# Moving the q, k, v, beta projection into the recurrent scan of a delta-rule attention layer

## The chip, the cores and the metric

The kernel runs on one NeuronCore of a Trainium2 chip. TensorE multiplies matrices into PSUM, VectorE and ScalarE do arithmetic on SBUF and PSUM, GpSimd (POOL) does arithmetic on SBUF, and SyncE (SP) issues most of the DMAs. Each engine works through its own instructions in program order, and semaphores tie the engines together. The metric is the device time of one execution in microseconds, as the median of several runs. All tiles that matter here are float32.

## The reference, cut to what matters

The first half of the layer is computed over 8 sequences of 1024 steps with 256 features. The second half, a mixture of experts over the 8192 tokens, is not touched by the change.

```python
normed = (x - mu) * lax.rsqrt(var + LN_EPS) * ln_g + ln_b
proj = normed @ w_qkvb + b_qkvb                 # 256 -> 1024
q, k, v, beta_pre = jnp.split(proj, 4, axis=-1)
beta = jax.nn.sigmoid(beta_pre)
q, k, v, beta = (heads(q), heads(k), heads(v), heads(beta))   # 16 heads of 16
k = k / jnp.maximum(jnp.linalg.norm(k, axis=-1, keepdims=True), NORM_EPS)
def step(S, inp):
    q_t, k_t, v_t, beta_t = inp
    retrieval = jnp.einsum('bhij,bhj->bhi', S, k_t)
    S = S + jnp.einsum('bhi,bhj->bhij', beta_t * (v_t - retrieval), k_t)
    o_t = jnp.einsum('bhij,bhj->bhi', S, q_t)
    return (S, o_t)
_, out_t = lax.scan(step, S0, (q, k, v, beta))
return x + scan_out @ w_out + b_out
```

Sequence times head gives 8 x 16 = 128 independent lanes, one for each partition. Each has a 16 x 16 state S.

## The kernel before

The program is a series of blocks that follow one another, each closed by a barrier over all engines.

`moments` loads all of x (8 DMAs of 1 MB on SP, then the weights in pieces with 64-byte rows) and takes the row statistics of 64 tiles of 128 tokens on VectorE. `project` normalizes a tile, transposes it on TensorE (L282), lets ScalarE apply gain and offset (L264), multiplies by the weights (L293, two products of 128x512 for each of 128 outputs), adds the bias on VectorE while it empties PSUM (L241), and writes the result to `lanes_dram` (L219).

`scan` then reads `lanes_dram` back with one lane in each partition. It goes through 16 windows of 64 steps, and each window is 16 blocks of 4 steps. The functions of one block n, with b its place in the window and h one half of the state rows:

- VectorE: `retrieve(h)` multiplies S (PSUM) by the keys (L791), `reduce(h)` sums that to `diff` in PSUM (L801), `apply_x(h)` and `sum_x(h)` multiply by the 4x4 matrix X and sum to U in SBUF (L809, L821), and `expand(h)` makes the outer products of U with the keys (L828), where the keys are a copy in PSUM. The order is retrieve 0, reduce 0, retrieve 1, apply 0, reduce 1, sum 0, a free place (`free(1)`), expand 0, apply 1, sum 1, expand 1.
- TensorE: `update(n)` adds the outer products to S, first half 0, then half 1 (L556). `outputs` gathers what the outputs need (L563): 10 pieces after an even block, 6 + 4 after an odd one. `turn_back` is one transpose after an even block (L586). In blocks 6 to 8 `sum_g` and in blocks 9 to 13 `sum_h` sum the products of key pairs for the next window (L594, L603).
- ScalarE: `copy_state` copies S to SBUF (L481) once VectorE's retrieve has read it, and `update(n)` waits for that. `put_v`, `copy_keys`, `copy_turned`, `evacuate` follow, and in block 8 `copy_g`, which waits for the end of `sum_g`.
- GpSimd: multiplies the state by the queries (L713) and U by KQ (L722), forms the pair products (L653) and solves for X of the next window (L672 to L702).

VectorE's work for the next window's keys (squares, norm, scaling) lies in blocks 3 and 4. Windows 2 to 13 run on VectorE as the body of a loop over pairs of windows; windows 0, 1, 14 and 15 are written out.

`attn_out`, `route` and `experts` follow the scan.

## Time and profile before

| | |
|---|---|
| median of 3 runs | 2551.22 us (2551.13 to 2563.01) |
| the profiled execution | 2551.9 us, span 2550.1 us |
| VectorE | busy 1722.7 us, 68% of the span |
| TensorE | busy 1851.8 us, 73% |
| GpSimd | busy 1408.1 us, 55% |
| ScalarE | busy 646.5 us, 25% |
| mean granted TensorE clock | 0.915 of full speed (full speed is 2.4 GHz, the lower level is 1.2 GHz) |

The shares are averages over stages with different limits, so they do not tell which engine bounds a stage. A VectorE row that starts before the row ahead of it ends is normal: an instruction that does not depend on the one ahead starts about 0.09 us before that one's end.

### The profile page before, as it was taken

Reading aid. Unit: us, or ns where it says so; the run is one execution under the profiler, and the core shown is the slowest. Engines: PE = TensorE matmul, PEld = TensorE weight load, DVE = VectorE, ACT = ScalarE, POOL = GpSimd, SP = SyncE. Lnnn points to the kernel's source line nnn. Section 1 sums busy time; section 2 is a strip of 40 time slices with the busy share of each in tenths; the row PEclk is TensorE's granted clock in tenths of the full one; section 3 lists DMA queues with packets and bytes.
Section 4 is the critical chain, followed back from the end, with each engine's and each line's share of the span. In section 5 each row is a group of like instructions: output and inputs, shape, how many; then the busy total and the mean of one; then the engine's idle time right before and its main releaser. Section 6 shows DMA issues by size and latency. Waiting matters only on the chain. (4 is left out here: it accounts for less than half of the span.)

```text
span 2550.1 us, 38198 instructions
## 1 busy us (share of the span) xinstructions
PE 1851.8 (73%) x11078; PEld 1498.6 (59%) x11078; DVE 1722.7 (68%) x3964; ACT 646.5 (25%) x1751; POOL 1408.1 (55%) x1162
## 2 busy tenths in 40 slices
PE   0999657777777787777777777775768895567665
PEld 0444347666766776667676666765545552556664
DVE  4444359999899899899999899995545545322221
ACT  0100122333232223223232322322333321122221
POOL 0000068777877877787788678764500000666675
PEclk9999869999999989998999999998889998788787
DMA  6667600011001001100100110003522224577673
GB/s 156 129 143 146 170 5 34 10 42 41 22 20 41 33 8 41 42 21 21 42 33 8 42 41 33 9 9 98 172 65 74 83 79 153 141 168 169 164 170 76
DMA packets 295937, 188.34 MB, mean 74 GB/s; under 512 B 198320, under 2 KB 285488, under 8 KB 293680
## 3 DMA queue, kind: packets, MB, share of 16 engines
q1 hardware_dynamic: 281520, 164.44, 23.0%
q0 software_dynamic: 14336, 23.08, 5.1%
q14 instruction: 62, 0.51, 0.1%
q8 instruction: 19, 0.31, 0.1%
HBM read 115.87 MB, written 71.61 MB: 74 GB/s over the span
## 5 line engine op out<-in xcount | busy, mean ns | idle before, releaser
L556 PE MATMUL sc_S<-sc_outer,ident 128*128 128x128 f32 x4096 | 626.0, 302 | 367.4 <-DVE sc_outer L828 340.3
L556 PEld LDWEIGHTS sc_S<-sc_outer,ident 128*128 128x128 f32 x4096 | 535.2, 205 | 465.5 <-issue 383.6
L713 POOL TENSOR_TENSOR sc_sqp<-sc_Sc,sc_lanes 128x1024 f32<-128x1024 f32 x256 | 518.5, 2025 | 297.9 <-ACT sc_Sc L481 289.0
L481 ACT COPY sc_Sc<-sc_S 128x128 f32<-128x128 f32 x512 | 192.9, 383 | 917.1 <-DVE sc_prod L791 916.8
L801 DVE TENSOR_REDUCE sc_diff<-sc_prod 128x32 f32<-128x544 f32 x512 | 370.8, 724 | 25.0
L791 DVE TENSOR_TENSOR sc_prod<-sc_S,sc_lanes 128x512 f32<-128x512 f32 x512 | 351.2, 686 | 53.1 <-PE sc_S L556 26.4
L828 DVE TENSOR_TENSOR sc_outer<-sc_U,sc_keys 128x512 f32<-128x512 f32 x512 | 350.8, 685 | 18.3
L563 PE MATMUL sc_OT<-ident,sc_sqp 128*128 128x128 f32 x2048 | 282.7, 284 | 0.0
L563 PEld LDWEIGHTS sc_OT<-ident,sc_sqp 128*128 128x128 f32 x2048 | 250.7, 149 | 0.0
L293 PE MATMUL pj_pj<-pj_W,pj_nT 128*128 128x512 f32 x512 | 223.8, 595 | 0.0
L722 POOL TENSOR_TENSOR sc_uq<-sc_U,sc_KQ 128x256 f32<-128x256 f32 x256 | 194.9, 762 | 6.9 <-DVE sc_U L821 6.4
L241 DVE TENSOR_TENSOR pj_stage<-pj_pj,pj_bias 128x512 f32<-128x512 f32 x128 | 88.4, 691 | 131.1 <-PE pj_pj L293 131.1
L637 POOL MEMSET sc_zero<- 128x128 f32 x1 | 0.2, 205 | 304.0 <-POOLq L57 304.0
L809 DVE TENSOR_TENSOR sc_xprod<-sc_X,sc_diff 128x128 f32<-128x128 f32 x512 | 142.7, 279 | 36.7 <-POOL sc_X L702 36.7
L293 PEld LDWEIGHTS pj_pj<-pj_W,pj_nT 128*128 128x128 f32 x512 | 96.8, 191 | 116.2 <-issue 112.9
L1450 PEld LDWEIGHTS ex_gu<-ex_xT,ex_wgu 128*96 128x96 f32 x1024 | 154.4, 203 | 10.4 <-issue 1.7
L1450 PE MATMUL ex_gu<-ex_xT,ex_wgu 128*96 128x128 f32 x1024 | 156.8, 319 | 1.1 <-ACT ex_xT L1486 0.6
L1402 POOL MEMSET ex_zero<- 128x1 f32 x1 | 0.1, 98 | 281.4 <-POOLq L57 281.4
L821 DVE TENSOR_REDUCE sc_U<-sc_xprod 128x32 f32<-128x128 f32 x512 | 143.8, 281 | 8.8
L1524 DVE SCALAR_TENSOR_TENSOR ex_junk<-ex_vr,ex_goal,ex_tok 128x128 f32<-128x128 f32 x64 | 22.5, 351 | 168.5 <-DMA ex_vr<-counts_dram,ex_row_cur 168.4
L1437 PE MATMUL ex_tp<-ex_ident,ex_xg 128*128 128x128 f32 x128 | 31.3, 332 | 141.7 <-DMA ex_xg<-rows_dram,ex_tok_cur 141.6
L1375 POOL DMA_INDIRECT out_dram<-ex_yw,ex_tok_cur x64 | 104.2, 1628 | 37.0 <-issue 37.0
(159 smaller groups left out, 2739.7 us busy)
## 6 DMA issues: line engine op xcount, KB each, us to landing
lanes_dram<-pj_stage SPq DMA_DIRECT2D x64, 512.0 KB, 3.8
sc_lanes<-lanes_dram SPq DMA_DIRECT2D x16, 2048.0 KB, 7.6
ex_wgu<-in_L_ffn_w_gate_dram SPq DMA_DIRECT2D x64, 192.0 KB, 2.8
ex_wgu<-in_L_ffn_w_up_dram SPq DMA_DIRECT2D x64, 192.0 KB, 3.3
ex_wd<-in_L_ffn_w_down_dram SPq DMA_DIRECT2D x64, 192.0 KB, 3.9
rows_dram<-rt_rows SPq DMA_DIRECT2D x16, 640.0 KB, 3.3
x_sb<-in_L_attn_x_dram SPq DMA_DIRECT2D x8, 1024.0 KB, 11.9
scan_dram<-sc_ow SPq DMA_DIRECT2D x16, 512.0 KB, 3.5
```

The lines of the kernel that those rows point to most:

```text
L293: last = pe.matmul(pj[k % NP][:], nT[:, s, j, r * P:(r + 1) * P], W[:, j, half * GN:(half + 1) * GN], start=j == 0, stop=j == KC - 1)
L481: act.copy(Sc[:, i % RS, :, h * HI:(h + 1) * HI].rearrange("p j i -> p i j"), S[h][:, 0:HI * HD].rearrange("p (i j) -> p i j", j=HD)).then ...
L556: last = pe.matmul(S[h][:, 0:HI * HD].rearrange("p (i j) -> p i j", j=HD), m["ident"][:], outer[:, h, :, t, :], start=False, stop=t == MB ...
L563: return pe.matmul(OT[:, 0:P], piece.rearrange("p r t -> p (r t)"), m["ident"][:], start=start, stop=stop, is_transpose=True)
L713: pool.tensor_tensor(sqp[:, g, :, r].rearrange("p j (t i) -> p j t i", i=HD), Sc[:, b % RS].rearrange("p j (o i) -> p j o i", o=1) .broadc ...
L722: pool.tensor_tensor(uq[:, g, :, r].rearrange("p s (t i) -> p s t i", i=HD), U[:, b % R].rearrange("p i (s o) -> p s o i", o=1) .broadcast ...
L791: v.tensor_tensor(prod[:, b % 2, half[h], :, 0:HD], S[h][:, 0:HI * HD].rearrange("p (i o j) -> p i o j", o=1, j=HD) .broadcast_to([P, HI, ...
L801: v.tensor_reduce(diff[:, h], prod[:, b % 2, half[h]], AX.X, ALU.add, negate=True).then_inc(step[h], 1)
L809: v.tensor_tensor(xprod[:, h], X[:, s, b, half[h], :].rearrange("p i (a b) -> p i a b", b=MB), diff[:, h].rearrange("p i (o b) -> p i o b" ...
L821: v.tensor_reduce(U[:, b % R, half[h], :], xprod[:, h], AX.X, ALU.add).then_inc(u_ready, 1)
L828: v.tensor_tensor(outer[:, h], U[:, b % R, half[h], :].rearrange("p i (t o) -> p i t o", o=1) .broadcast_to([P, HI, MB, HD]), key_copy, AL ...
L1450: last = pe.matmul(gu[d][0:FH, g * 2 + f, :], WGU[:, r, g, k, f * FH:(f + 1) * FH], xT[:, d, k, :], start=k == 0, stop=k == KC - 1)
```

## The change

- `moments` and `project` go. A new block `front` loads x in the order of time, with the first 128 steps of all sequences on SP and the other seven chunks on ScalarE's queue, loads the weights with whole rows, and projects the first 128 steps, enough for windows 0 and 1. It still takes the statistics of all 64 tiles.
- The other 896 steps are projected inside the scan, during windows 0 to 13, each for the window two ahead. SP loads a chunk of x (`load_x`), ScalarE normalizes it (`normalize_x`), TensorE transposes it in blocks 5, 7, 9 and 11 (`turn_x`), ScalarE applies gain and offset (`copy_nT`), TensorE makes one 128x512 product in every block, so two for one output (`project`), VectorE empties PSUM and adds the bias in `free(1)` of every even block (`evacuate_lanes`), and SP writes to `lanes_dram` (`store_lanes`).
- To make room in PSUM for `pj`, the copies of the keys go: `expand` reads them from `lanes` in SBUF. U is summed into PSUM (`Up`, in the same bank as `diff`, two banks by turns), and ScalarE copies it to SBUF for GpSimd (`copy_u`), which therefore multiplies it one block later (`in_block`).
- TensorE's loop in the scan now has two windows in its body, and more windows are written out.

```diff
@@ front
+            def chunk(r): return x[:, r * P:(r + 1) * P, :].rearrange("b p d -> p b d")
+            sp.dma_start(xs[:, 0], chunk(0)).then_inc(x_in[0], 16)
+            sp.dma_start(W[:], w_qkvb.rearrange("(k p) f -> p k f", p=P)).then_inc(w_in, 16)
...
+            act.wait_ge(x_in[0], 16)
+            act.wait_ge(w_in, 64)
+            for r in range(1, BT):
+                act.dma_start(xs[:, r], chunk(r)).then_inc(x_in[part(r)], 16)
+            roots(0, 0, B)
+            act.wait_ge(chain, CHAIN)
+            for b in range(B):
+                act.activation(xh[:, b], xs[:, 0, b], ACT.Identity, ...).then_inc(xh_ready, 1)
+                if b % 2 == 1:
+                    act.wait_ge(tp_ready, g + 1)
+                    for k in range(KC):
+                        act.activation(nT[:, :, k, 2 * g:2 * g + 2, :]..., tp[g % 2][:, k]..., ACT.Identity, ...)
+            roots(1, B, TILES)
...
+            for q in range(GROUPS):          # 16, VectorE
+                v.wait_ge(pj_ready, q + 1)
+                v.tensor_tensor(stage[:, g, ...], pj[q % NP][:]..., by_head(bias[:], half), ALU.add).then_inc(staged, 1)
+                for k in range(4):
+                    if i < TILES:
+                        statistics(i)
+                        i += 1
+            norms(B, TILES, 1)
@@ scan, buffers
-        keys = [pb(f"keys{h}", [P, WIN // 2, HD]) for h in range(2)]
-        diff = pb("diff", [P, 2, HI, MB])
+        DU = [pb(f"DU{h}", [P, 512]) for h in range(2)]
+        pj = pb("pj", [P, GN])
+        diff = [d[:, 0:HD * MB].rearrange("p (h i t) -> p h i t", h=2, t=MB) for d in DU]
+        Up = [d[:, HD * MB:2 * HD * MB].rearrange("p (i t) -> p i t", t=MB) for d in DU]
@@ scan, ScalarE
+            def copy_u(n, i):
+                act.wait_ge(outer_ready[1], n + 2)
+                act.copy(U[:, i % R], Up[i % 2]).then_inc(uc_ready, 1)
...
             def window(...):
                 for i in range(NB):
+                    if i > 0 or later(n, 1):
+                        copy_u(n - 1, (i - 1) % NB)
                     copy_state(n, i)
...
+                    if i % 2 == 0 and 0 <= i - TURN_AT - 1 < B and turns:
+                        copy_nT(w + 1, 1 - s, (i - TURN_AT - 1) // 2)
+                    if 0 <= i - NORM_AT < B // 2 and s == 1 and normalizes:
+                        for j in range(2):
+                            normalize_x(p + 2, 2 * (i - NORM_AT) + j)
-                    if i == KEYS_AT and not last:
-                        copy_keys(w + 1, 1 - s, 0)
                     if i == G_COPY and not last:
                         copy_g(w + 1, 1 - s)
@@ scan, TensorE
+            def project(x, u, step):
+                q, k = step // 2, step % 2
+                if k == 0:
+                    pe.wait_ge(staged, x * 8 + (q + 1))
+                    pe.wait_ge(nT_ready, x * 8 + (2 * g + 3))
+                last = pe.matmul(pj[:], nT[:, u, k, ...], by_head(W[:, k], half), start=k == 0, stop=k == 1)
+                if k == 1:
+                    last.then_inc(pj_ready, 1)
...
                 for b in range(NB):
                     update(n)
                     if b % OB == 0 and later(n, 2 * OB):
                         turn_back(w * NO + (b // OB - 2))
                     if later(n, OB):
                         outputs(w * NO + (b // OB - 1), (b // OB + 1) % 2, b % OB)
+                    if b % 2 == 1 and 0 <= b - TURN_AT < B and turns:
+                        turn_x(1 - s, (b - TURN_AT) // 2)
+                    if b < NB - AHEAD and projects:
+                        project(w, s, b + AHEAD)
+                    if b >= NB - AHEAD and projects and goes_on:
+                        project(w + 1, 1 - s, b + AHEAD - NB)
                     if not last:
                         if 0 <= b - G_AT < G_PARTS:
                             sum_g(...)
@@ scan, GpSimd
                 for b in range(NB):
+                    if b > 0:
+                        in_block(n - 1, w, s, b - 1)
                     pool.wait_ge(Sc_ready, n * 2 + 3)
@@ scan, VectorE
+            def evacuate_lanes(x, q):
+                v.wait_ge(pj_ready, x * 8 + (q + 2))
+                if half == 0:
+                    v.wait_ge(lanes_out[g % 2], x * 64 + (32 * (g // 2) + 1))
+                v.tensor_tensor(stage[:, g % 2, ...], pj[:]..., by_head(bias[:], half), ALU.add).then_inc(staged, 1)
...
                     def free(k):
+                        if k == 1 and b % 2 == 0 and projects:
+                            evacuate_lanes(w, b // 2)
...
-                        v.tensor_reduce(U[:, b % R, half[h], :], xprod[:, h], AX.X, ALU.add).then_inc(u_ready, 1)
+                        v.tensor_reduce(Up[b % 2][:, half[h], :], xprod[:, h], AX.X, ALU.add).then_inc(u_ready, 1)
...
-                        v.tensor_tensor(outer[:, h], U[:, b % R, half[h], :]..., key_copy, ALU.mult)
+                        v.tensor_tensor(outer[:, h], Up[b % 2][:, half[h], :]..., key, ALU.mult)
```

How the instructions stand. TensorE in window 0, from the update of block 7 to that of block 9. Before:

```order
L556 MATMUL sc_S<-sc_outer,ident 128x128 x8
L563 MATMUL sc_OT<-ident,sc_sqp 128x128 x6
L563 MATMUL sc_OT<-ident,sc_uq 128x128 x4
L594 MATMUL sc_GH<-sc_gprod,ident 128x96 x5
L556 MATMUL sc_S<-sc_outer,ident 128x128 x8
L586 MATMUL sc_O<-ident,sc_oT 128x128
L563 MATMUL sc_OT<-ident,sc_sqp 128x128 x10
L594 MATMUL sc_GH<-sc_gprod,ident 128x96 x6
L556 MATMUL sc_S<-sc_outer,ident 128x128 x8
```

And now, at the same place:

```order
L580 MATMUL sc_S<-sc_outer,ident 128x128 x8
L587 MATMUL sc_OT<-ident,sc_sqp 128x128 x6
L587 MATMUL sc_OT<-ident,sc_uq 128x128 x4
L623 MATMUL sc_O<-ident,sc_xw 128x64 x4
L635 MATMUL sc_pj<-pj_W,pj_nT 128x512
L646 MATMUL sc_GH<-sc_gprod,ident 128x96 x5
L580 MATMUL sc_S<-sc_outer,ident 128x128 x8
L610 MATMUL sc_O<-ident,sc_oT 128x128
L587 MATMUL sc_OT<-ident,sc_sqp 128x128 x10
L635 MATMUL sc_pj<-pj_W,pj_nT 128x512
L646 MATMUL sc_GH<-sc_gprod,ident 128x96 x6
L580 MATMUL sc_S<-sc_outer,ident 128x128 x8
```

After the odd block the four transposes of x (L623) and one product (L635) stand behind the outputs and ahead of the sums; after the even block one product does.

VectorE in the first even block of the loop's body, from the first sum over X to the last expand. Before:

```order
L821 TENSOR_REDUCE sc_U<-sc_xprod 128x32
L828 TENSOR_TENSOR sc_outer<-sc_U,sc_keys 128x512
L809 TENSOR_TENSOR sc_xprod<-sc_X,sc_diff 128x128
L821 TENSOR_REDUCE sc_U<-sc_xprod 128x32
L828 TENSOR_TENSOR sc_outer<-sc_U,sc_keys 128x512
```

And now:

```order
L910 TENSOR_REDUCE sc_DU<-sc_xprod 128x32
L849 ISA
L851 ISA
L852 TENSOR_TENSOR sc_stage<-sc_pj,pj_bias 128x512
L915 TENSOR_TENSOR sc_outer<-sc_DU,sc_lanes 128x512
L901 TENSOR_TENSOR sc_xprod<-sc_X,sc_DU 128x128
L910 TENSOR_REDUCE sc_DU<-sc_xprod 128x32
L915 TENSOR_TENSOR sc_outer<-sc_DU,sc_lanes 128x512
```

The new row L852 stands between the sum and the expand that reads it. The ISA rows only set up values that its waits compare with.

ScalarE around `copy_g` of block 8, written-out window 1. Before:

```order
L492 COPY sc_oT<-sc_OT 128x128
L458 COPY sc_keys<-sc_lanes 128x512
L463 COPY sc_X<-sc_beta 128x256x4
L466 ACTIVATE sc_G<-sc_GH 128x96
L481 COPY sc_Sc<-sc_S 128x8x16 x2
```

And now:

```order
L509 COPY sc_oT<-sc_OT 128x128
L475 ACTIVATE pj_nT<-sc_O,pj_off,pj_gain 128x128 x2
L480 COPY sc_X<-sc_beta 128x256x4
L483 ACTIVATE sc_G<-sc_GH 128x96
L459 COPY sc_U<-sc_DU 128x64
L498 COPY sc_Sc<-sc_S 128x8x16 x2
```

The copy of U stands between the copy of G and the copy of the state of block 9, for which TensorE's next update waits.

## Rows read from the trace of the kernel before

**Rows 1.** Stages (us): busy time of PE, PEld, DVE, ACT, POOL; PEclk; DMA share; GB/s.

```profile
57.20:305.50 248.30, 237.41 (x640) 112.60 (x640) 108.06 (x192) 23.16 (x32) 0.00 (x0) 0.99 0.65 135
305.50:347.90 42.40, 12.03 (x68) 11.35 (x68) 7.94 (x11) 9.84 (x16) 25.93 (x22) 0.62 0.26 99
347.90:1755.20 1407.30, 1051.62 (x7705) 953.82 (x7705) 1290.17 (x2617) 411.06 (x1212) 1078.81 (x797) 0.95 0.08 27
```

**Rows 2.** Timeline of the loads and statistics: start, us, engine, line, instruction.

```profile
9.90 5.32 DVE L146 BATCH_NORM_STATS2 stats<-x_sb  x16 [8.94 <-DMA x_sb<-in_L_attn_x_dram]
28.28 5.33 DVE L146 BATCH_NORM_STATS2 stats<-x_sb  x16 [0.79 <-DMA x_sb<-in_L_attn_x_dram]
33.64 0.27 DVE L97 TENSOR_TENSOR mu<-stats 128x64 f32<-128x64 f32 x1
38.88 0.20 DVE L162 TENSOR_SCALAR rs<-r 128x64 f32<-128x64 f32 x1
53.03 0.51 SPq L183 DMA_DIRECT2D pj_off<-in_L_attn_ln_b_dram  x1
57.22 1.38 DVE L231 TENSOR_SCALAR pj_xh<-x_sb,r,shift 128x256 f32<-128x256 f32 x4 [18.14 <-DMA pj_off<-in_L_attn_ln_b_dram]
```

**Rows 3.** Groups by line of the projection: xcount | busy us, mean ns | idle before.

```profile
L293 PE MATMUL pj_pj<-pj_W,pj_nT 128*128 128x512 f32 x512 | 223.8, 595 | 0.0
L293 PEld LDWEIGHTS pj_pj<-pj_W,pj_nT 128*128 128x128 f32 x512 | 96.8, 191 | 116.2 <-issue 112.9 <-DVE pj_stage L241 3.3
L264 ACT ACTIVATE pj_nT<-pj_tp,pj_off,pj_gain 128x512 f32<-128x512 f32 x32 | 23.2, 774 | 211.1 <-PE pj_pj L293 185.8 <-PE pj_tp L282 25.4
```

**Rows 4.** Timeline from the last PSUM emptying of the projection to the scan's first load.

```profile
297.79 0.69 DVE L241 TENSOR_TENSOR pj_stage<-pj_pj,pj_bias 128x512 f32<-128x512 f32 x1 [1.02 <-PE pj_pj L293]
...
305.55 7.91 SPq L410 DMA_DIRECT2D sc_lanes<-lanes_dram  x2
```

**Rows 5.** Timeline ahead of the first block of the scan.

```profile
318.79 0.30 ACT L486 ACTIVATE sc_prod<-sc_lanes 128x64 f32<-128x64 f32 x1
...
324.90 6.22 PE L594 MATMUL sc_GH<-sc_gprod,ident 128*128 128x96 f32 x32 [17.40 <-POOL sc_gprod L653]
```

**Rows 6.** Timeline of block 8 of a window in the loop, VectorE and the weight loads.

```profile
743.97 0.69 DVE L791 TENSOR_TENSOR sc_prod<-sc_S,sc_lanes 128x512 f32<-128x512 f32 x1
745.55 0.47 PEld L563 LDWEIGHTS sc_OT<-ident,sc_uq 128*128 128x128 f32 x4
746.02 0.28 DVE L809 TENSOR_TENSOR sc_xprod<-sc_X,sc_diff 128x128 f32<-128x128 f32 x1
746.22 0.72 DVE L801 TENSOR_REDUCE sc_diff<-sc_prod 128x32 f32<-128x544 f32 x1
746.85 0.28 DVE L821 TENSOR_REDUCE sc_U<-sc_xprod 128x32 f32<-128x128 f32 x1
747.24 0.69 DVE L828 TENSOR_TENSOR sc_outer<-sc_U,sc_keys 128x512 f32<-128x512 f32 x1
```

**Rows 7.** TensorE's updates in three odd blocks, with its idle time ahead; the copy of G.

```profile
742.77 2.39 PE L556 MATMUL sc_S<-sc_outer,ident 128*128 128x128 f32 x16 [0.51 <-DVE sc_outer L828]
753.00 0.25 ACT L466 ACTIVATE sc_G<-sc_GH 128x96 f32<-128x96 f32 x1 [3.75 <-PE sc_GH L594]
753.58 2.07 PE L556 MATMUL sc_S<-sc_outer,ident 128*128 128x128 f32 x16 [0.61 <-ACT sc_Sc L481]
763.98 2.28 PE L556 MATMUL sc_S<-sc_outer,ident 128*128 128x128 f32 x15 [0.79 <-DVE sc_outer L828]
```

**Rows 8.** Groups by line of VectorE, first block of the scan to its last.

```profile
L801 DVE TENSOR_REDUCE sc_diff<-sc_prod 128x32 f32<-128x544 f32 x511 | 370.1, 724 | 25.0
L791 DVE TENSOR_TENSOR sc_prod<-sc_S,sc_lanes 128x512 f32<-128x512 f32 x510 | 349.8, 686 | 53.1 <-PE sc_S L556 26.4 <-issue 12.4
L821 DVE TENSOR_REDUCE sc_U<-sc_xprod 128x32 f32<-128x128 f32 x512 | 143.8, 281 | 8.8
L809 DVE TENSOR_TENSOR sc_xprod<-sc_X,sc_diff 128x128 f32<-128x128 f32 x512 | 142.7, 279 | 36.7 <-POOL sc_X L702 36.7
```

More of the change, by code:

```diff
@@ new lines, in _ @@
+            v.wait_ge(x_in[0], 16)
+            for i in range(B):
+                statistics(i)
+            v.wait_ge(stat, B)
+            norms(0, B, 0)
+            v.wait_ge(w_in, 64)
+            i = B
+            for q in range(GROUPS):
+                g, half = q // 2, q % 2
+                v.wait_ge(pj_ready, q + 1)
+                v.tensor_tensor(stage[:, g, half * GN:(half + 1) * GN].rearrange("p (h a j) -> p h a j", a=4, j=HD),
+                                pj[q % NP][:].rearrange("p (h a j) -> p h a j", a=4, j=HD), by_head(bias[:], half),
+                                ALU.add).then_inc(staged, 1)
+                for k in range(4):
+                    if i < TILES:
+                        if i % B == 0:
+                            v.wait_ge(x_in[part(i // B)], 16 * parts[part(i // B)])
+                        statistics(i)
+                        i += 1
@@ L297, in _ @@
-            pe.wait_ge(w["w_in"], 16 * w["loads"])
-            transposes(0, 0)
-            transposes(0, 1)
-            products(0, 0, 0, 6)
-            transposes(1, 0)
-            products(0, 0, 6, 8)
-            products(0, 1, 0, 6)
-            transposes(1, 1)
-            products(0, 1, 6, 8)
-            with pe.Fori(1, B - 1) as b:
-                for s in range(2):
-                    products(b, s, 0, 6)
-                    transposes(b + 1, s)
-                    products(b, s, 6, 8)
@@ L311, in _ @@
-            products(B - 1, 0, 0, 8)
-            products(B - 1, 1, 0, 8)
-def scan(nc, m, lanes_dram, scan_dram):
+            pe.wait_ge(w_in, 64)
+            for q in range(GROUPS):
+                g, half = q // 2, q % 2
+                pe.wait_ge(nT_ready, 2 * (g % 4 + 1))
+                if q >= NP:
+                    pe.wait_ge(staged, q - NP + 1)
+                for j in range(KC):
+                    last = pe.matmul(pj[q % NP][:], nT[:, g // 4, j, 2 * (g % 4):2 * (g % 4) + 2, :]
+                                     .rearrange("p b t -> p (b t)"),
+                                     by_head(W[:, j], half), start=j == 0, stop=j == KC - 1)
+                last.then_inc(pj_ready, 1)
@@ L317, in scan @@
+def scan(nc, m, w, x, lanes_dram, scan_dram):
     with ExitStack() as c:
@@ L328, in sem @@
             return sems[-1]
+        W, bias, gain, off, nT = (w[n] for n in ("W", "bias", "gain", "off", "nT"))
+        HT = P // 2
         HI = HD // 2
@@ new lines, in window @@
+            def window(p, s, lane_loads=True, project=True, x_loads=True):
+                w = p * 2 + s
+                if project:
+                    store_lanes(w)
+                if s == 0 and x_loads:
+                    sp.wait_ge(tp_ready, p * 8 + 9)
+                    sp.nop().then_inc(passed, 1)
+                    load_x(p + 2)
+                if lane_loads:
+                    sp.wait_ge(outer_ready[1], w * NB + (NB + 1))
+                    sp.wait_ge(sqp_ready, w * NB + (NB + 1))
+                    sp.nop().then_inc(passed, 1)
+                    for k in range(2):
+                        sp.wait_ge(lanes_out[k], w * 64 + (64 + 1))
+                    sp.nop().then_inc(passed, 1)
+                    load(w + 2, s)
+                store(w, s)
@@ L431, in _ @@
             for s in range(2):
-                store(NWIN - 2 + s, s)
+                window(NWIN // 2 - 2, s, x_loads=False)
+            for s in range(2):
+                window(NWIN // 2 - 1, s, lane_loads=False, project=False, x_loads=False)
             for s in range(2):
@@ L533, in _ @@
             put_v(0, 0)
-            act.wait_ge(k_ready, 2)
-            act.copy(keys[0][:], kind(0, k_)[:, 0:WIN // 2, :]).then_inc(keys_ready, 1)
+            for j in range(B):
+                normalize_x(1, j)
+            for g in range(PAIRS_OF_B):
+                copy_nT(0, 0, g)
             copy_g(0, 0)
@@ L800, in reduce @@
                             v.wait_ge(v_ready, n + 2)
-                        v.tensor_reduce(diff[:, h], prod[:, b % 2, half[h]], AX.X, ALU.add, negate=True
+                            if later(n, 2):
+                                v.wait_ge(uc_ready, n)
+                        v.tensor_reduce(diff[b % 2][:, h], prod[:, b % 2, half[h]], AX.X, ALU.add, negate=True
                                         ).then_inc(step[h], 1)
```

412 lines of the change are left out of this document (206 added, 206 removed).

## The prediction

> **What bounds the kernel now.** I read the stages first [rows 1]. From 57.2 to 305.5 us TensorE is busy for 237.4 of 248.3 us: the projection is bound by its products. From 347.9 to 1755.2 us, the scan, VectorE is busy for 1290 of 1407 us at 27 GB/s of DMA: VectorE's chain of ten operations a block bounds it. The 795 us from there to the end of the span (2550.1) are not touched. Ahead of the projection VectorE waits until 57.2 us for the weights [rows 2].
>
> In the scan TensorE has 75% busy time, but what counts is when its work is due. In a block of the loop [rows 6] VectorE starts retrieve at 743.97, sum 0 at 746.85 and expand 0 at 747.24. I call these T, T + 2.88 and T + 3.27. TensorE's first update of an even block's successor starts when expand has ended, and its idle time just ahead is 0.51, 0.61 and 0.79 us in the blocks that carry sums [rows 7]. So there is 0.5 to 0.8 us of room where the change puts a product of two records. One record is 223.8 / 512 = 0.437 us, and a last one lasts 0.595 until its result can be read [rows 3].
>
> **The front.** New chain to the scan's first load, against 305.55 us:
>
> - The loads: each burst of statistics waits for 2 MB of x, and three further bursts' data took 28.28 - 9.90 = 18.38 us [rows 2], so 3.05 us per MB. The first chunk lands near 6.9 us. The weights (1 MB), bias (0.5 MB) and two short vectors follow on the same queue: 4.6 us more at that rate, so with the vectors about 12 us.
> - ScalarE only then issues seven 1 MB loads, ahead of its square roots. No row shows that cost on ScalarE. It lies between 0.51 us, the issue of a short vector, and 3.05 us, if the data holds the issue up [rows 2]; I take 2.2, nearer to the second as these are 1 MB loads in a row, so 15 us. Roots start near 27 us, and half of the 5.4 us of norms (33.64 to 39.08 [rows 2]) follows: 30.
> - ScalarE does 8 normalizations and 8 copies of 128x256. Between 0.25 us for 128x96 [rows 7] and 0.77 for 128x512 [rows 3] I take 0.5: 8 us, and 4 us for the transposes that it waits for: 42.
> - 16 outputs of 4 records: TensorE 1.75 us each, VectorE 0.60 + 4 x 0.33 = 1.93 us for 14 of them: VectorE decides, about 31 us with a slow start, and the second norms take 5.4: 79. The stores of 4 MB run beside it. Before, 7.1 us went from the last emptying's end (298.48) to the scan's load [rows 4]. The last store now lies under the norms, so I add 5: **84 us**, saving 221.5. Bounds 70 and 97.
>
> **Ahead of the first block.** ScalarE is through with its start at 319.09 and TensorE's sums start at 324.90 [rows 5]. Now 8 normalizations (4 us) and four rounds of transposes and two copies (about 1.8 each, not overlapped, as `tp` is one buffer) come between, and two products of 0.9 to 1.7 us ahead of the sums: 319.1 + 4 + 7.2 + 2 = 332, 7 us late. **+6**; bounds 0 and 12.
>
> **VectorE's new operation.** 112 outputs are emptied in the scan. In an even block the emptying stands between sum 0 and the expand that depends on it. An instruction that doesn't depend starts 0.20 after one of 0.28 (746.02, 746.22 [rows 6]), while expand starts 0.39 after the sum. So emptying could start at T + 3.07 and expand at T + 3.67 (0.69 less 0.09 of overlap): +0.40, not +0.69, because the gap behind the sum is filled.
>
> But it waits for TensorE. After an odd block TensorE has loaded its last output piece at 746.02, T + 2.05 [rows 6]. A weight load of 0.19 [rows 3] and two records make the result readable at T + 2.05 + 0.19 + 0.44 + 0.60 = T + 3.28. Expand starts at T + 3.88: **+0.61** in blocks 0, 2 and 14. In block 4, VectorE's squares at the end of block 3 give TensorE time, but the reciprocal already fills the gap: **+0.60**. In blocks 6, 8, 10 and 12 the four transposes of x stand ahead, 0.47 for four loads of such pieces [rows 6]: **+1.06** each. A window's sum is 1.83 + 0.60 + 4.24 = 6.67 us.
>
> **TensorE behind even blocks.** The product (0.97 with its load) is put ahead of the sums, and the next update waits behind it on the engine; VectorE's next retrieve waits for that. Block 7 is late by 0.97 - 0.51 = 0.46, and block 11, and I take 13 as the same, by 0.97 - 0.79 = 0.18 [rows 7]. Block 9 is a chain of its own: the copy of G waits for the last sum, and the state's copy and then the update (already 0.61 late) wait for the copy of G [rows 7]. The product delays all of it by 0.97 and the copy of U adds 0.25 (as the 128x96 copy): **+1.22**. Sum 2.04 us.
>
> So a window costs 8.71 us, and 6.9 for window 13, which has no transposes: 13 x 8.71 + 6.9 = **+120**.
>
> **U in PSUM, keys in SBUF.** Expand had one operand in each memory and still has; retrieve, with S in PSUM and keys in SBUF, takes 0.686 us for the same 512 elements [rows 8]: 0. The sum's destination moves to PSUM. `diff` already goes there: 724 ns for 544 elements, against 281 for 128 into SBUF; with 1.06 ns per element ((686 - 279) / 384) 441 of the 443 ns are length [rows 8], so the price is 2 ns, 512 times: **+1**. The bounds are 0 and the rival below. The Trainium skill speaks against this move: "Perfetto Trace Analysis", section "Optimizing Scalar/DVE Operations", puts VectorE's access overhead at about 60 ns on SBUF and 125 on PSUM. By it I would estimate 512 x 65 ns = 33 us; the row of `diff` shows no such surcharge.
>
> **What hides, and what goes.** The copies of U and nT and the normalizations add some 10 us a window to ScalarE, which is busy for 411 of 1407 us; GpSimd has the same work and more time. The wait for X at window starts, 36.7 less the first block's 24.9 [rows 8], should go, as a window is 8 us longer: **-11**. DMA traffic grows from 27 to about 60 GB/s, against 135 in the projection: 0. If a window's steps came late, ScalarE's sigmoid in block 2 would hold `copy_state`; the load starts at a window's end and has 14 us. The last block's output goes through one copy more: +1.
>
> **The clock.** The granted clock averages 0.95 in the scan [rows 1], so about 10% of it lies at 1.2 GHz, and VectorE waited 26.4 us for S [rows 8]. With less room on TensorE a stretch at 1.2 GHz costs more, while more work on it may make such stretches rarer. Bounds: -20 (all gone but block 9's share) and +44 (the same 140 us lose half, 70, of which 26 are paid today). Nothing tells which end is nearer, so I take the middle: **+12**.
>
> **The sum.** 2551.9 - 221.5 + 6 + 120 + 1 - 11 + 1 + 12 = 2459.4 us against the profiled execution, which stands 0.7 above the median: **2459 us**. The front's and the clock's bounds make 2425 to 2490 of it.
>
> **The rivals.**
>
> - *TensorE is in time.* If the weight load hides and the chip starts products sooner than the rows let me add up, the emptying costs 0.40 x 112 = 45, and only the chain at block 9 stays, 17: 62 in place of 120, and the clock costs nothing: 2459 - 58 - 12 = 2389. For it: TensorE is idle for 25% of the scan [rows 1]. Against it: the due times above, which hold in every window.
> - *A read of PSUM behind a write to it waits longer.* No pair of VectorE's operations in the scan before reads from PSUM what the operation just ahead wrote there, and 24 such pairs a window arise (sum, expand). Expand starts 0.11 after the sum's end now [rows 6]; if that doubled, 16 x 24 x 0.11 = 42 us: 2501. The page named above points the same way.
> - *The clock term at its upper end*, 44 in place of 12, and emptying later by the second half of a product (0.87 us at 1.2 GHz) in 25 of the blocks that wait: 2459 + 32 + 22 = 2513.
> - *TensorE becomes the bound*, at 1.2 GHz. Its work in a block (update 2.0, as in [rows 7], outputs 1.1, product 0.97, sums and transposes 0.7: 4.8 at full clock) then takes 9.6 us against VectorE's 6.0 (1407 / 256 and the emptying's half). Each such block loses 3.6 us, so 92 / 3.6 = 26 of the 224 projecting blocks, beyond today's, is where it decides. At 60 it is 2459 + 216 = 2675, slower than before. For it: TensorE would be over 80% busy, with less room than now. Against it: the projection before, with TensorE busy for 96%, ran at 0.99 of full clock [rows 1].
>
> **How the numbers follow.** The forecast has 0.52, TensorE in time 0.22, the PSUM read 0.10, the clock 0.11, TensorE as the bound 0.05. The range of 2385 to 2515 takes in the times of the first four and leaves out the last and the tails; the likeliest alone has 2425 to 2490. A measurement of this kernel tells about 0.5%, 13 us, from no change. Faster 0.94, same 0.02, slower 0.04.
>
> **What would show it.** The scan's first load should be near 84 us, its first block's apply near 132, and its span near 1530. The emptying should take 0.69 and wait for L635 by about 0.2 us in blocks 0, 2 and 14 and 0.6 in 6 to 12; waits of VectorE for S should be longest in block 9. The sum into `Up` should take 0.28. It would be wrong if the sum or expand got longer, if the granted clock in the scan fell below 0.9, or if ScalarE waited for loads in block 2.

## The result and the profile after

The changed kernel takes **2438.5 us** (median of 4 runs, 2437.7 to 2439.3) against 2555.0 for the kernel before (4 runs): a ratio of 0.954, 95% interval 0.9513 to 0.9567, so 117 us less. The prediction said 2459, range 2385 to 2515. The profiled execution took 2439.27 us, with a span of 2437.4.

The stages of the changed kernel, in the columns of [rows 1]: front up to the scan's first load, from there to the first block's apply, the scan, and the rest.

```profile
0.00:79.50 79.50, 33.31 (x80) 15.59 (x80) 37.07 (x111) 10.67 (x21) 0.70 (x6) 0.96 0.68 178
79.50:127.10 47.60, 16.59 (x88) 13.26 (x88) 7.95 (x11) 16.24 (x31) 25.91 (x22) 0.61 0.29 111
127.10:1638.83 1511.73, 1255.53 (x8356) 1032.78 (x8356) 1365.25 (x2729) 501.94 (x1588) 1081.25 (x796) 0.96 0.18 49
1638.83:2437.40 798.57, 553.34 (x2666) 424.22 (x2666) 290.54 (x1065) 199.71 (x489) 303.30 (x339) 0.84 0.48 129
```

Against [rows 1], where these stages began at 0, 305.55, 347.9 and 1755.2: the front is 226.0 us shorter, the stretch ahead of the first apply 5.2 longer, the scan 104.4 longer, the rest 3.7 longer. The sum is -112.7, the difference of the two spans. VectorE still bounds the scan, busy for 1365 of 1512 us. The rest is not touched by the change; over the profiles of this study it took between 795 and 812 us, so its 3.7 is no finding.

VectorE's groups in the changed kernel, in the columns of [rows 8]:

```profile
L893 DVE TENSOR_REDUCE sc_DU<-sc_prod 128x32 f32<-128x544 f32 x512 | 370.3, 723 | 37.1 <-DVE sc_prod L881 35.0
L915 DVE TENSOR_TENSOR sc_outer<-sc_DU,sc_lanes 128x512 f32<-128x512 f32 x512 | 351.8, 687 | 13.7
L881 DVE TENSOR_TENSOR sc_prod<-sc_S,sc_lanes 128x512 f32<-128x512 f32 x512 | 351.1, 686 | 58.4 <-PE sc_S L580 36.0 <-issue 12.7
L910 DVE TENSOR_REDUCE sc_DU<-sc_xprod 128x32 f32<-128x128 f32 x512 | 147.9, 289 | 8.8
L901 DVE TENSOR_TENSOR sc_xprod<-sc_X,sc_DU 128x128 f32<-128x128 f32 x512 | 141.7, 277 | 34.1 <-POOL sc_X L775 34.1
L852 DVE TENSOR_TENSOR sc_stage<-sc_pj,pj_bias 128x512 f32<-128x512 f32 x112 | 77.1, 688 | 24.2 <-PE sc_pj L635 23.8
```

The old operations last what they lasted. New are the emptying (L852, 112 times 0.69 us) and its wait for TensorE: 23.8 us in 52 instructions, those of blocks 6, 8, 10 and 12 of the 13 windows that have transposes. Where it is paid shows in the mean time from one block's first retrieve to the next, by place in the window, over the eleven windows 2 to 12 (us; worked out from the timelines; blocks 3, 5 and 15, which hardly change, are in the sum only; e2, e3, e4 and e11 are runs told below):

```
block     before   after     e2      e3      e4     e11
0           6.53    6.28    6.07    6.13    5.44    6.07
1           5.51    5.46    5.59    5.52    6.07    5.35
2           5.19    5.78    5.73    5.78    5.27    5.72
4           6.50    7.51    7.51    7.52    6.92    7.51
6           5.19    6.48    5.74    6.41    5.27    5.72
7           5.36    5.49    5.31    5.38    6.56    5.26
8           5.24    6.35    5.75    6.41    5.44    5.79
9           5.52    6.53    6.52    5.54    7.62    6.19
10          5.20    6.04    5.73    6.12    5.43    5.72
11          5.19    5.27    5.27    5.27    6.26    5.26
12          5.20    6.39    5.73    6.39    5.27    5.72
13          5.20    5.27    5.27    5.27    6.26    5.26
14          5.19    5.81    5.73    5.80    5.27    5.71
window     88.91   96.67   93.89   95.54   95.36   93.14
```

Blocks 8 and 9 of such a window, in the timeline of the changed kernel (start, us, engine, line; the time idle ahead in brackets):

```profile
557.32 1.13 PE L635 MATMUL sc_pj<-pj_W,pj_nT 128*128 128x512 f32 x2
...
558.57 0.69 DVE L852 TENSOR_TENSOR sc_stage<-sc_pj,pj_bias 128x512 f32<-128x512 f32 x1 [0.61 <-PE sc_pj L635]
559.18 0.68 DVE L915 TENSOR_TENSOR sc_outer<-sc_DU,sc_lanes 128x512 f32<-128x512 f32 x1
559.99 2.40 PE L580 MATMUL sc_S<-sc_outer,ident 128*128 128x128 f32 x16 [0.46 <-DVE sc_outer L915]
...
564.29 1.47 PE L646 MATMUL sc_GH<-sc_gprod,ident 128*128 128x96 f32 x12
565.80 0.25 ACT L483 ACTIVATE sc_G<-sc_GH 128x96 f32<-128x96 f32 x1 [5.51 <-PE sc_GH L646]
565.95 0.21 ACT L459 COPY sc_U<-sc_DU 128x64 f32<-128x64 f32 x1
566.52 2.05 PE L580 MATMUL sc_S<-sc_outer,ident 128*128 128x128 f32 x16 [0.75 <-ACT sc_Sc L498]
567.71 0.69 DVE L881 TENSOR_TENSOR sc_prod<-sc_S,sc_lanes 128x512 f32<-128x512 f32 x1 [1.33 <-PE sc_S L580]
```

In block 8 VectorE waits 0.61 us for the product and then empties it. In block 9 the copy of G has waited 5.51 us for TensorE's last sum (3.75 in [rows 7]), the copy of U and of the state follow, the update waits for those, and VectorE 1.33 us for the update.

### The profile page after: what moved, and what is told of

It reads as the page before. It is cut to its first block and busy times, and to the rows that moved or that the text cites. A ratio compares the mean times of both kernels' runs of the same rounds, so it can differ in the third digit from the quotient of the medians.

```text
span 2437.4 us, 39049 instructions
## 1 busy us (share of the span) xinstructions
PE 1858.8 (76%) x11190; PEld 1485.9 (61%) x11190; DVE 1700.8 (70%) x3915; ACT 728.6 (30%) x2129; POOL 1411.2 (58%) x1162
## 5 line engine op out<-in xcount | busy, mean ns | idle before, releaser
L580 PE MATMUL sc_S<-sc_outer,ident 128*128 128x128 f32 x4096 | 615.9, 299 | 268.0 <-DVE sc_outer L915 237.5
L580 PEld LDWEIGHTS sc_S<-sc_outer,ident 128*128 128x128 f32 x4096 | 528.1, 203 | 425.3 <-issue 251.6
L893 DVE TENSOR_REDUCE sc_DU<-sc_prod 128x32 f32<-128x544 f32 x512 | 370.3, 723 | 37.1 <-DVE sc_prod L881 35.0
L915 DVE TENSOR_TENSOR sc_outer<-sc_DU,sc_lanes 128x512 f32<-128x512 f32 x512 | 351.8, 687 | 13.7
L635 PE MATMUL sc_pj<-pj_W,pj_nT 128*128 128x512 f32 x448 | 237.5, 613 | 0.0
L459 ACT COPY sc_U<-sc_DU 128x64 f32<-128x64 f32 x256 | 54.8, 214 | 487.1 <-DVE sc_outer L915 487.0
L901 DVE TENSOR_TENSOR sc_xprod<-sc_X,sc_DU 128x128 f32<-128x128 f32 x512 | 141.7, 277 | 34.1 <-POOL sc_X L775 34.1
L910 DVE TENSOR_REDUCE sc_DU<-sc_xprod 128x32 f32<-128x128 f32 x512 | 147.9, 289 | 8.8
L1525 PEld LDWEIGHTS ex_tp<-ex_ident,ex_xg 128*128 128x128 f32 x128 | 16.9, 165 | 150.8 <-DMA ex_xg<-rows_dram,ex_tok_cur 90.5
L726 POOL TENSOR_TENSOR sc_hprod<-sc_lanes 128x1024 f32<-128x1024 f32 (+1 forms) x64 | 98.2, 1550 | 0.0
```

What stands on the lines that cost most here:

```text
L580: last = pe.matmul(S[h][:, 0:HI * HD].rearrange("p (i j) -> p i j", j=HD), m["ident"][:], outer[:, h, :, t, :], start=False, stop=t == MB ...
L635: last = pe.matmul(pj[:], nT[:, u, k, 2 * g:2 * g + 2, :].rearrange("p b t -> p (b t)"), by_head(W[:, k], half), start=k == 0, stop=k == 1)
L893: v.tensor_reduce(diff[b % 2][:, h], prod[:, b % 2, half[h]], AX.X, ALU.add, negate=True).then_inc(step[h], 1)
L901: v.tensor_tensor(xprod[:, h], X[:, s, b, half[h], :].rearrange("p i (a b) -> p i a b", b=MB), diff[b % 2][:, h].rearrange("p i (o b) -> p ...
L910: v.tensor_reduce(Up[b % 2][:, half[h], :], xprod[:, h], AX.X, ALU.add).then_inc(u_ready, 1)
L915: v.tensor_tensor(outer[:, h], Up[b % 2][:, half[h], :].rearrange("p i (t o) -> p i t o", o=1) .broadcast_to([P, HI, MB, HD]), key, ALU.mu ...
```

## The experiments

The profiled scan of the changed kernel took 1543.5 us from its first retrieve to its last expand; another run with the same scan (e6) took 1536.3. So differences under 8 us are read from places in the block, not from totals.

**e1, no wait for the copy of U.**

```diff
                             v.wait_ge(v_ready, n + 2)
-                            if later(n, 2):
-                                v.wait_ge(uc_ready, n)
```

> The changed kernel, without VectorE's wait for the copy of U ahead of reduce 0. The order is kept by the chain copy of U, copy of the state, update, retrieve. Theory: this second wait against a register's value is what made the gap ahead of reduce 0 0.19 us instead of 0.12, and with it the odd blocks of the loop no shorter than before. The gap returns to 0.12 us in the 208 blocks that run in loops, 0.07 x 208 = 15 us less: about 2424 us. Rival: the gap comes from diff and U in one PSUM bank. Then the gap stays at 0.19 us and the time at 2438 us.

Measured: 2431.6 us (ratio 0.9508, 0.948 to 0.9537). From retrieve 0 to reduce 0 it is 0.82 us again as before, where the changed kernel had 0.89, at every place but block 4: the wait was the cause of the gap. But only blocks without a late product gain it, as 11 and 13 (5.27 to 5.20). In block 12 the time from sum 0 to expand 0 grew from 1.45 to 1.52: the product's end sets it. So the scan, 1533.1, is 3 to 10 us shorter, not 15.

**e2, the product of odd blocks right behind the update.**

```diff
                     update(n)
+                    if b % 2 == 1:
+                        ahead(w, s, b)
...
-                    if b < NB - AHEAD and projects:
-                        project(w, s, b + AHEAD)
-                    if b >= NB - AHEAD and projects and goes_on:
-                        project(w + 1, 1 - s, b + AHEAD - NB)
+                    if b % 2 == 0:
+                        ahead(w, s, b)
```

(`ahead` holds the four lines taken out.)

> The changed kernel, with TensorE's product in odd blocks put right behind the update, ahead of the output pieces and the transposes of x. Theory (the prediction's step): the emptying waits in blocks 6, 8, 10 and 12 because these pieces stand ahead of its product. The 52 waits of 0.46 us go, 24 us less: about 2414 us. Rival: the same work still stands ahead of the next update on TensorE, so that VectorE waits for S as long as it waited for the product: 2438 us, with the wait moved from the emptying to retrieve.

Measured: 2403.1 us (ratio 0.9402, 0.9366 to 0.9438), scan 1506.5. The emptying of the same block 8 now starts without a wait:

```profile
640.30 0.68 DVE L858 TENSOR_TENSOR sc_stage<-sc_pj,pj_bias 128x512 f32<-128x512 f32 x1
```

In the table blocks 6, 8, 10 and 12 are all as long as block 2: 0.31 to 0.74 us shorter than in the changed kernel. The scan gains 30 to 37 us, more than the 24 of the waits. So the pieces ahead of the product were the cause, and no other wait took its place.

**e3, the copies for G behind the copy of the state.**

```diff
                     copy_state(n, i)
+                    if i == G_COPY + 1 and not last:
+                        copy_g(w + 1, 1 - s)
...
-                    if i == G_COPY and not last:
-                        copy_g(w + 1, 1 - s)
```

> The changed kernel, with ScalarE's two copies for G moved from the end of block 8 behind the copy of the state in block 9. Theory (the prediction's step): in block 9 the update waits for the copy of the state, which stands behind the copies of G and U on ScalarE. The update's wait of 0.75 us for the state goes, 14 times: 10 us less, about 2428 us, and VectorE's wait for S in block 9 falls from 1.3 to 0.6 us. Rival: TensorE's sums decide there, and ScalarE's order changes less than 2 us: 2437 us.

Measured: 2424.2 us (ratio 0.9482, 0.9445 to 0.9519), scan 1525.5. Block 9 in the timeline:

```profile
655.71 1.48 PE L646 MATMUL sc_GH<-sc_gprod,ident 128*128 128x96 f32 x12
657.02 2.07 PE L580 MATMUL sc_S<-sc_outer,ident 128*128 128x128 f32 x16
657.22 0.25 ACT L483 ACTIVATE sc_G<-sc_GH 128x96 f32<-128x96 f32 x1
...
658.14 0.69 DVE L881 TENSOR_TENSOR sc_prod<-sc_S,sc_lanes 128x512 f32<-128x512 f32 x1 [0.33 <-PE sc_S L580]
```

The update starts behind the sums with no wait, VectorE waits 0.33 in place of 1.33 us, and block 9 falls from 6.53 to 5.54, as long as before the change. What the change had cost in this block went with ScalarE's order.

**e4, ScalarE empties; the bias is a third product.**

```diff
+                    pe.matmul(pj[:], ones[0:1, :], by_head(bias[0:1, :], half), start=True, stop=False)
                 last = pe.matmul(pj[:], nT[:, u, k, 2 * g:2 * g + 2, :].rearrange("p b t -> p (b t)"),
-                                 by_head(W[:, k], half), start=k == 0, stop=k == 1)
+                                 by_head(W[:, k], half), start=False, stop=k == 1)
...
+                act.copy(stage[:, g % 2, half * GN:(half + 1) * GN], pj[:]).then_inc(staged, 1)
```

> The changed kernel, with the bias added by a third product (a row of ones, one row of the bias) and pj emptied by a plain copy on ScalarE. Theory: VectorE's time is the scan's, so its operation (about 0.5 us in each of 112 blocks) and its wait for TensorE (0.46 us in 52) go: 56 + 24 = 80 us less, about 2358 us. Rival: where sums stand on TensorE too (blocks 6 to 13), the update then comes late by what the emptying hid, 1.0 us of the product and 0.44 of the new one, and only blocks 0, 2, 4 and 14 gain, some 2.4 us a window: 34 us less, 2404 us. If the product of the bias makes TensorE late everywhere, the time rises above 2438 us.

Measured: 2429.4 us (ratio 0.9501, 0.9468 to 0.9535). The rival's mechanism holds, but not its 2404: even blocks fall to 5.27 to 5.44 (block 4 to 6.92), blocks 7, 9, 11 and 13 rise by 1.0 to 1.1 us, and block 1, which the rival left out, by 0.6. Behind block 8:

```profile
654.94 1.12 PE L646 MATMUL sc_pj<-pj_bias,sc_ones 1*128 1x512 f32 x2
655.99 1.12 PE L647 MATMUL sc_pj<-pj_W,pj_nT 128*128 128x512 f32 x2
656.02 0.69 DVE L916 TENSOR_TENSOR sc_outer<-sc_DU,sc_lanes 128x512 f32<-128x512 f32 x1
656.95 1.47 PE L658 MATMUL sc_GH<-sc_gprod,ident 128*128 128x96 f32 x12
...
660.38 0.69 DVE L882 TENSOR_TENSOR sc_prod<-sc_S,sc_lanes 128x512 f32<-128x512 f32 x1 [2.42 <-PE sc_S L591]
```

VectorE's expand is done at 656.71, but TensorE still has the sums, behind them come the copies of G and of the state, and VectorE waits 2.42 us. Blocks 8 and 9 together take 13.06 us against 12.88 in the changed kernel, 10 and 11 take 11.69 against 11.31. Taking the emptying from VectorE alone turned its wait for the product into a wait for the update.

**e5, U in SBUF again**, with the keys still read from SBUF; e1's wait goes too.

```diff
-                        v.tensor_reduce(Up[b % 2][:, half[h], :], xprod[:, h], AX.X, ALU.add).then_inc(u_ready, 1)
+                        v.tensor_reduce(U[:, b % R, half[h], :], xprod[:, h], AX.X, ALU.add).then_inc(u_ready, 1)
```

> The changed kernel with U back in SBUF: VectorE's sum writes it there, ScalarE copies nothing, and expand reads both operands from SBUF. Theory (the prediction's step): U's place is worth 1 us, so the sum stays at 0.28 and expand at 0.69 us; only the wait for the copy goes, as in the run without that wait: about 2431 us. Rival: expand, now without an operand in PSUM, shares SBUF with GpSimd's operations and gets longer. Each 0.1 us on its 512 instructions is 51 us: 2480 us or more.

Measured: **2802.0 us** (ratio 1.0963, 1.0928 to 1.0999), the largest effect of the study. VectorE's group of expand, and then a stretch of the timeline:

```profile
L912 DVE TENSOR_TENSOR sc_outer<-sc_U,sc_lanes 128x512 f32<-128x512 f32 x512 | 694.9, 1357 | 13.8
```

```profile
942.99 2.02 POOL L799 TENSOR_TENSOR sc_sqp<-sc_Sc,sc_lanes 128x1024 f32<-128x1024 f32 x1 [2.62 <-ACT sc_Sc L498]
943.56 2.00 DVE L912 TENSOR_TENSOR sc_outer<-sc_U,sc_lanes 128x512 f32<-128x512 f32 x1
```

Expand doubles to 1.36 us on average. This one, 0.69 us of work, begins 0.57 us into GpSimd's product and ends at 945.56, 0.55 us after that product has ended at 945.01. Of the 512 expands 387 begin during a GpSimd operation. All but nine of them, which begin close to its end, end 0.54 to 0.56 us after a GpSimd operation's end and last up to 2.84 us. The other 125 take 0.69. In the changed kernel, with U in PSUM, 440 expands begin during a GpSimd operation, and none takes more than 0.69 (all worked out from the timelines).

**e12, e5 with one sixteenth of GpSimd's product.**

```diff
-                    pool.tensor_tensor(sqp[:, g, :, r].rearrange("p j (t i) -> p j t i", i=HD),
+                    pool.tensor_tensor(sqp[:, g, 0:1, r].rearrange("p j (t i) -> p j t i", i=HD),
```

> The kernel with U in SBUF (2802 us), with GpSimd's product of the state and the queries cut to the first of its 16 rows, 64 elements in place of 1024; the other rows are left at zero, so that part of the scan's output is left out. Theory: VectorE's expand with both operands in SBUF stands still while a GpSimd operation runs that reads SBUF; its 1.36 us are 0.69 plus such waits, most of them behind this product. They fall to 0.8 us or less, and the time by 512 x 0.5 = 260 us or more, to 2540 us. Rival: two operands in SBUF take VectorE longer by themselves; then expand stays at 1.3 us or more and the time near 2800 us.

Measured: 2562.1 us (ratio 1.003, 1.0006 to 1.0054): 240 us less than e5. VectorE's expand, and where it still is long:

```profile
L913 DVE TENSOR_TENSOR sc_outer<-sc_U,sc_lanes 128x512 f32<-128x512 f32 x512 | 485.8, 949 | 13.8
```

```profile
943.48 2.33 POOL L773 TENSOR_TENSOR sc_X<-sc_X,sc_beta 128x768 f32<-128x768 f32 x1
...
944.32 2.03 DVE L913 TENSOR_TENSOR sc_outer<-sc_U,sc_lanes 128x512 f32<-128x512 f32 x1
...
946.90 0.69 DVE L913 TENSOR_TENSOR sc_outer<-sc_U,sc_lanes 128x512 f32<-128x512 f32 x1
```

Two operands in SBUF alone cost nothing (0.69 at 946.90). The expand at 944.32 ends 0.54 us behind the end of another GpSimd operation (945.81). The mean fell to 0.95, not 0.8, because GpSimd's other operations moved into the way: 235 expands begin during one of them, 147 in e5.

**e6, the front's loads issued by SP.**

```diff
-            for r in range(1, BT):
-                act.dma_start(xs[:, r], chunk(r)).then_inc(x_in[part(r)], 16)
             roots(0, 0, B)
```

(the same loop on SP, ahead of its stores, with the same two waits).

> The changed kernel with the seven loads of x in the front issued by SP in place of ScalarE. Theory (the prediction's step): the square roots wait 14.3 us behind these issues, and the whole front follows them, so the scan's first load comes at 65 us in place of 79.5: about 2424 us. Rival: the front is paced by the arrival of x and by the statistics of 56 tiles on VectorE, which then wait: the load comes at 75 us or later, 2434 us or more.

Measured: 2422.6 us (ratio 0.9473, 0.9444 to 0.9502). First the front of the changed kernel, then that of this one:

```profile
10.43 14.34 ACTq L184 DMA_DIRECT2D fr_xs<-in_L_attn_x_dram  x7
...
26.10 0.30 ACT L177 ACTIVATE r<-var,fr_eps 128x8 f32<-128x8 f32 x1
...
39.82 29.09 PE L267 MATMUL fr_pj<-pj_W,pj_nT 128*128 128x512 f32 x64
...
79.52 0.35 SPq L381 DMA_DIRECT2D sc_lanes<-lanes_dram  x1
```

```profile
10.48 14.53 SPq L159 DMA_DIRECT2D fr_xs<-in_L_attn_x_dram  x7
...
11.88 0.30 ACT L181 ACTIVATE r<-var,fr_eps 128x8 f32<-128x8 f32 x1
...
25.59 29.41 PE L269 MATMUL fr_pj<-pj_W,pj_nT 128*128 128x512 f32 x64
...
66.32 0.35 SPq L383 DMA_DIRECT2D sc_lanes<-lanes_dram  x1
```

The root starts 14.22 us earlier and the load 13.20: the issues on ScalarE were on the path nearly whole.

**e9, the root of the norms behind the copy of U** (block 4).

```diff
                         copy_u(n - 1, (i - 1) % NB)
+                    if i == NORMS + 1 and not last:
+                        norms(w + 1)
...
-                    if i == NORMS and not last:
-                        norms(w + 1)
```

> The changed kernel, with ScalarE's square root of the next window's norms (end of block 3, where it waits for VectorE's squares) moved behind the copy of U in block 4. Theory: GpSimd's product with U waits for that copy, which waited behind the root; so it starts 0.03 us ahead of VectorE's limit on the norms, and that one takes 0.78 us in place of 0.18 in 15 windows, the part of block 4's cost that the prediction lacks. With the copy ahead the product is through in time: 0.6 us less in block 4, about 9 us in all, 2430 us. Rival: block 4 is longer because the reciprocal and the emptying both stand ahead of expand; then it stays at 7.5 us and the time at 2438 us.

Block 4 before the change, and in the changed kernel:

```profile
542.85 0.75 POOL L722 TENSOR_TENSOR sc_uq<-sc_U,sc_KQ 128x256 f32<-128x256 f32 x1
...
544.41 0.68 DVE L791 TENSOR_TENSOR sc_prod<-sc_S,sc_lanes 128x512 f32<-128x512 f32 x1
...
545.00 0.18 DVE L756 TENSOR_SCALAR sc_inv<-sc_inv 128x64 f32<-128x64 f32 x1
...
545.22 0.73 DVE L801 TENSOR_REDUCE sc_diff<-sc_prod 128x32 f32<-128x544 f32 x1
```

```profile
530.25 0.68 DVE L881 TENSOR_TENSOR sc_prod<-sc_S,sc_lanes 128x512 f32<-128x512 f32 x1
...
530.52 0.20 ACT L459 COPY sc_U<-sc_DU 128x64 f32<-128x64 f32 x1
...
530.81 0.77 POOL L784 TENSOR_TENSOR sc_uq<-sc_U,sc_KQ 128x256 f32<-128x256 f32 x1 [2.09 <-ACT sc_U L459]
530.84 0.78 DVE L837 TENSOR_SCALAR sc_inv<-sc_inv 128x64 f32<-128x64 f32 x1
...
531.54 0.71 DVE L893 TENSOR_REDUCE sc_DU<-sc_prod 128x32 f32<-128x544 f32 x1
```

Measured: 2437.9 us (ratio 0.9544, 0.9525 to 0.9563), no change. The limit (TENSOR_SCALAR, the `maximum` with NORM_EPS) fell from a mean of 0.74 to 0.20 us, so GpSimd's product was what held it. But the load of ScalarE's table for the root now stands behind the copy:

```profile
528.21 0.21 ACT L459 COPY sc_U<-sc_DU 128x64 f32<-128x64 f32 x1 [2.31 <-DVE sc_outer L915]
528.44 1.28 ACT L452 ACT_TABLE_LOAD   x1
...
530.03 0.20 DVE L837 TENSOR_SCALAR sc_inv<-sc_inv 128x64 f32<-128x64 f32 x1 [0.20 <-ACT sc_inv L452]
```

VectorE waits 0.20 us for the root, and block 4 fell by only 0.14 us, from 7.51 to 7.37. The theory is right on the stall and wrong on what its removal brings.

**e11, the emptying at the block's end.**

```diff
-                        if k == 1 and b % 2 == 0 and projects:
+                        if k == 2 and b % 2 == 0 and projects:
```

> The changed kernel, with VectorE's emptying moved from between sum 0 and expand 0 to the end of the block, behind expand 1. Theory (the prediction's steps): TensorE's product is then ready long before, so the 52 waits of 0.46 us go, 24 us; but the gap behind sum 0, which the emptying filled, stands open again, and the operation costs 0.60 us in place of 0.50, 112 times, 11 us: 13 us less, about 2425 us. Rival: at the block's end VectorE's next retrieve often waits for the update anyway, so there the emptying is partly free and the gain is 40 us or more, 2400 us; or the later emptying holds up TensorE's next product and the time rises.

Measured: 2391.6 us (ratio 0.9346, 0.9318 to 0.9374), scan 1493.2: the rival. All waits for the product are gone, even blocks take 5.71 to 5.79 (0 and 4 aside), 0.46 more than blocks 7, 11 and 13, and VectorE's wait for S fell from 36.0 to 19.2 us. Those 0.46 are what an emptying in time costs behind sum 0 too (e2: 5.73 against 5.27), so filling that gap brought nothing over this place.

**e7, four edits together (e1, e2, e3 and e6); e8, e7 with blocks 0, 2 and 4 emptied by ScalarE; e10, e8 with e9's edit.** e8 on top of e7:

```diff
+        ON_ACT = (0, 1, 2)
...
+                elif q in ON_ACT:
+                    pe.matmul(pj[:], ones[0:1, :], by_head(bias[0:1, :], half), start=False, stop=False)
```

> The changed kernel with four edits at once: no wait for the copy of U ahead of reduce 0, the product of odd blocks right behind the update, the copies for G behind the copy of the state in block 9, and the front's loads of x issued by SP. If the four are independent, the measured 10, 37 and 18 us of scan and the expected 14 of front add up to 79 us: about 2360 us. Rival: they share TensorE's time, so that a wait that one removes is filled by the next; then the three of the scan give no more than 45 us together, 2380 us.

> The kernel with the four edits, and the outputs of blocks 0, 2 and 4 (which have neither transposes nor sums on TensorE) emptied by ScalarE, with the bias as a third product. Theory: in these blocks VectorE's operation goes and TensorE has room for the product in the odd block ahead: 0.5, 0.5 and 0.6 us, about 1.6 us a window and 22 us in all below the kernel with the four edits: 2338 us. Rival: the product makes TensorE late in the odd blocks, as it was with all outputs on ScalarE, and half or all of it is lost: 2350 to 2360 us.

> The kernel with the four edits and ScalarE's emptying in blocks 0, 2 and 4, with the square root behind the copy of U as well. There the limit on the norms already takes only 0.2 to 0.33 us in most windows, since block 4's timing is another, so theory and rival differ little: 0 to 3 us less than 2353 us.

Measured: e7 2364.5 us (ratio 0.924, 0.9208 to 0.9273), so the edits add up. e8 **2353.2 us** (0.9217, 0.9182 to 0.9251), half of the gain expected: blocks 2 and 4 gain 0.36 and 0.56 us, but block 0 loses 0.26, as VectorE's wait for S behind it (ahead of block 1's first retrieve) grows from 0.16 to 0.90 us, and block 6 loses 0.23, for which no run shows the cause. e10 2361.0 (0.9235, 0.9215 to 0.9254): nothing, its scan is 1471.4 against 1470.8. e7 and e8 beat both kernels; their intervals overlap. A window of e7 takes 92.21 us, 3.30 more than before the change: the emptying, 0.44 to 0.47 us in each of blocks 2, 6, 8, 10, 12 and 14, and block 4, 1.01; block 0 is 0.48 shorter.

## Why the prediction came out as it did

What came is the forecast's case, 20 us shorter than it said. By its own steps:

- **The front**, -221.5 predicted, -226.0 measured (the load at 79.52, not 84). ScalarE's seven issues, a choice between bounds, took 14.34 us (15 predicted), and e6 shows that the path runs through them.
- **Ahead of the first block**, +6 predicted, +5.2 measured.
- **The emptying in blocks 0, 2 and 14**: +0.61 predicted; blocks 2 and 14 measure +0.59 and +0.62. The two halves were less exact: with an emptying in time it is 0.79 us from the start of sum 0 to that of expand 0, against 0.31 before (0.36 in blocks 0 and 8), so it adds 0.43 to 0.48, not 0.40: the 0.39 of the one block in [rows 6] was more than the mean. Its lateness is 0.05 to 0.07 in place of 0.21. The new wait ahead of reduce 0, which the prediction lacks, adds the 0.07 us that e1 takes away. In block 0 a shorter wait for X (by 0.43) and a shorter wait for S behind it (by 0.32) hide the cost.
- **Blocks 6, 8, 10 and 12**: +1.06 predicted, 1.29, 1.11, 0.84 and 1.19 measured, mean 1.11; e2 shows the transposes' and pieces' part.
- **Block 4**: +0.60 predicted, +1.02 measured. Between sum 0 and expand 0 it is 0.60 us longer (1.25 against 0.65), as predicted. Another 0.48 stands ahead of reduce 0 (1.29 against 0.81), and 0.07 is gained elsewhere in the block. Ahead of reduce 0 the limit on the norms is held by GpSimd's product with U. That product now waits for ScalarE's copy of U, which waits behind the root. The prediction said of the copies only that ScalarE had time.
- **Behind even blocks**: +2.04 predicted, +1.28 measured. Block 9 measured +1.01 of 1.22, and e3 shows its chain. Blocks 7, 11 and 13 measured 0.13, 0.07 and 0.07 of 0.46, 0.18 and 0.18; of these 0.07 is again reduce 0's wait. The step that was too dear took the idle time of [rows 7] as all the room and 0.97 us as the product's price. TensorE in block 6 of the changed kernel:

```profile
551.66 1.02 PE L635 MATMUL sc_pj<-pj_W,pj_nT 128*128 128x512 f32 x2
552.53 1.25 PE L646 MATMUL sc_GH<-sc_gprod,ident 128*128 128x96 f32 x10
...
553.61 2.30 PE L580 MATMUL sc_S<-sc_outer,ident 128*128 128x128 f32 x16
```

  The sums start 0.87 us after the product, and the next update 0.17 us ahead of the sums' end (553.78), so it did not wait for that end. By these figures the room is 0.68 where 0.51 stood and 0.96 where 0.79 stood, an estimate: block 7 would be late by 0.19 and the others not at all. VectorE's wait for S behind block 7 grew by 0.10, behind 11 and 13 not.
- **U in PSUM**, +1 predicted: the sum takes 289 ns against 281, so 4 us. In window 14, which projects nothing, blocks are no longer than before (85.9 us against 86.3). The rival of a longer read of PSUM is out: in blocks without an emptying expand 0 starts 0.31 us after sum 0 starts before the change, 0.32 after it. The Trainium skill's "Perfetto Trace Analysis", section "Optimizing Scalar/DVE Operations", gives about 60 ns for VectorE's access to SBUF and 125 to PSUM, by estimate 65 more; the trace shows 8 on this output.
- **The wait for X**, -11 predicted; outside the first block it fell from 11.8 to 4.4 us, -7.
- **The clock**, +12 predicted. This is the step that failed: it priced less room on TensorE as dearer stretches at 1.2 GHz. The granted clock is 0.96 in the scan against 0.95. In windows 2 to 12 it is at the lower level for 75 us in all, against 106 before, and in both kernels only within blocks 0 to 7: blocks 8 to 14, with four of the eight emptyings, see none of it. A window costs 7.76 us more, and 7.9 by the steps without the clock (8.71 less 11 / 14 for X), so nothing is left for this term. TensorE did not become the bound.

Terms of the window that were too small (block 4, by 0.4, and blocks 6 to 12, by 0.2) and too large (behind even blocks, by 0.8) nearly offset each other, which is luck. So most of the 17.6 us by which the scan came out shorter (104.4 for 122) is the clock's 12, the middle of a wide range.

What the prediction did not ask is why the change moves both operands. It noted that expand keeps one in each memory, and priced that at nothing. e5 and e12 show what that is worth: with both in SBUF the kernel takes 363 us more than the changed one. The Trainium skill states the rule in "SBUF — State Buffer", section "SBUF: two separate sides": VectorE with two inputs in SBUF and a GpSimd operation that reads SBUF share a pair of ports as an exclusive lock, held for the whole instruction. The traces agree: a held expand ends 0.54 to 0.56 us after GpSimd's operation, wherever in that operation it began.
